# A MetaFormer block on eight cores: FFN input scaled on GpSimd, x units scaled on VectorE, one rstd for both, three-step stagger, border copies from two queues

### What is the reference?

```python
x = x + conv_ref(_ln_c(x), ...)          # x: (4, 96, 256, 256); _ln_c: layer norm over the 96 channels
t = _to_tokens(x)                        # every pixel is a token of 96 numbers
t = t + ffn_ref(_ln_t(t), W1, b1, W2, b2)
x = _from_tokens(t, x)

# conv_ref
V, QK = conv1x1(x, Wv, bv), conv1x1(x, Wqk, bqk)
attn = softmax((q * SCALE) @ k.T + bias + MASK)      # shifted windows of 8x8 pixels, 3 heads of 32
out = attn @ v
conv = depthwise 5x5 convolution of V, reflected borders, + bdw
return conv1x1(conv + out, Wp, bp)

# ffn_ref: inputs and weights rounded to fp8 (5 bits of exponent, 2 of mantissa), sums to fp16
y = qlinear(relu(qlinear(x, W1, b1)), W2, b2)        # 96 -> 384 -> 96
```

### Which lines change?

1. The FFN input t is centred and scaled into fp8 on GpSimd (two instructions) in place of VectorE.
2. All units beside the steps are scaled by VectorE, four instructions each, one step after they were measured. ScalarE and GpSimd scale none of them.
3. In step n, t of chunk c1 and unit n are measured together: one train of statistics, one addition of the two epsilons, one rstd over 8 columns in place of two over 4. The measuring now stands behind the row maximum on VectorE.
4. A unit is measured in step n, scaled in n + 1, turned and multiplied in n + 2, stored in n + 3. The loops have 25, 25, 30 and 22 steps.
5. SyncE and ScalarE issue 12 border copies each. The corner copies are 16, those of the first 24 channels ahead, and the first three groups of the convolution wait for that part alone.
6. VectorE stores all convolution groups; ScalarE stores none.

```diff
-                for c0 in range(0, C, CHUNK):
-                    a, n = SLOTS * c0 + NB, SLOTS * CHUNK - NB
-                    for to, of, shift in halo_copies():
-                        sp.dma_start(view(area, a, 16, (1, n), at=to), view(v_own, PAD + a + shift, 16, (1, n), at=of)
-                                     ).then_inc(s_halo[c0 // CHUNK], 16)
+                copy_borders(sp, 0)
...
+                act.wait_ge(s_ve, units_of(wrap))
+                copy_borders(act, 1)
...
                 def from_halo(g):
-                    if g == 0:
-                        pe.wait_ge(s_corners, 1)
+                    if g == 0 or c0 <= CHUNK <= c0 + n:
+                        pe.wait_ge(s_corners, 2 if g else 1)
...
-                    if g % 2:
-                        dve.wait_ge(s_cv[1], g // 2 + 1)
+                    dve.wait_ge(s_cv, g + 1)
...
+                    sources = []
+                    if c1 is not None:
+                        dve.wait_ge(s_t, c1 + 1)
+                        sources.append((0, t_ring[c1 % T_RING], 4))
+                    if in_range(n, nxt):
+                        dve.wait_ge(s_xin[n % XIN_RING], 16 * (n // XIN_RING + 1))
+                        sources.append((4, xin[n % XIN_RING], unit_of(n, nxt)[2]))
+                    if sources:
+                        measure(n % 3, sources, s_link, 2 * measured(n, nxt) - 2, s_stat)
...
+                    if in_range(n - 1, nxt):
+                        u = n - 1
+                        dve.wait_ge(s_rl, measured(u, nxt))
+                        for t in range(unit_of(u, nxt)[2]):
+                            last = normalise(u, t)
+                        last.then_inc(s_xn, 1)
...
+                    unit = unit_of(n, nxt)[2] if in_range(n, nxt) else 0
+                    if c1 is not None or unit:
+                        rstd(n % 3, 4 if c1 is None else 0, 4 + unit, measured(n, nxt))
                     if back is not None:
                         pool.wait_ge(s_oe, back + 1)
                         gp.tensor_tensor(o_s, o_s, conv_tile(back), ALU.add).then_inc(s_oa, 1)
+                    if c1 is not None:
+                        gp.tensor_tensor(tc, t_ring[c1 % T_RING], meanvar[:, n % 3, 0:4, 0:1].broadcast_to([128, 4, C]),
+                                         ALU.subtract).then_inc(s_tc, 1)
+                        pool.wait_ge(s_tc, c1 + 1)
+                        gp.tensor_tensor(h8[c1 % 2], tc, small[:, n % 3, 2, 0:4].unsqueeze(2).broadcast_to([128, 4, C]),
+                                         ALU.mult, saturate=False).then_inc(s_h8, 1)
```

More of the change, by code:

```diff
@@ L43 @@
 LAG = 2
-BY_POOL = 17
 STEPS = UN + LAG + 4
@@ L157, in build @@
         s_go = {e: sem(f"s_go_{e}") for e in ("pe", "act", "dve", "pool")}
-        s_corners_dma = sem("s_corners_copied")
+        s_corners_dma = [sem(f"s_corners_copied{k}") for k in range(2)]
         s_zt_row = sem("s_zt_row")
@@ L259, in channel_groups, with halo_copies, copy_borders @@
             return [(c, min(per, C - c)) for c in range(0, C, per)]
[L263 to L269, removed]
+        def halo_copies(w):
+            own, other, side = 64 * w, 64 * (1 - w), 1 if w else -1
+            yield own, own + LAST_ROWS, -NB
+            yield own + 16, own + FIRST_ROWS, NB
+            yield own + 32, other + OUTER, side
+        def copy_borders(eng, w):
+            for k in range(2):
+                eng.wait_ge(s_st[k], 16 * UN // 2)
+            for c0 in range(0, C, CHUNK):
+                a, n = SLOTS * c0 + NB, SLOTS * CHUNK - NB
+                for to, of, shift in halo_copies(w):
+                    eng.dma_start(view(area, a, 16, (1, n), at=to), view(v_own, PAD + a + shift, 16, (1, n), at=of)
+                                  ).then_inc(s_halo[c0 // CHUNK], 16)
         def corner_copies():
@@ L295, in load_x @@
                 if u >= XIN_RING:
[L296 to L302, removed]
+                    sp.wait_ge(s_xn, u + 1 - XIN_RING)
+                    if not beside:
+                        sp.wait_ge(s_xna, u + 1 - XIN_RING)
                 sp.dma_start(flat(xin[u % XIN_RING]), xr[band * UNITS + u]).then_inc(s_xin[u % XIN_RING], 16)
@@ L337, in body @@
                 for n in range(last_step(nxt)):
-                    if n >= 1 and in_range(n + XIN_RING - 1, nxt):
-                        load_x(band + 1, n + XIN_RING - 1, True)
+                    if n >= 2 and in_range(n + XIN_RING - 2, nxt):
+                        load_x(band + 1, n + XIN_RING - 2, True)
                     load, store = chunks(n + 1)[0], chunks(n)[4]
@@ L481, in body @@
                 pe.wait_ge(s_qk0_e, 1)
-                for e in range(2):
-                    pe.wait_ge(s_ce[e], (len(groups) + 1 - e) // 2)
+                pe.wait_ge(s_ce, len(groups))
                 scores()
@@ L765, in link, with measure @@
                 dve.wait_ge(s_setup_link, links[0])
-            def statistics(src, k, link_sem, base, eps, done, between=(None, None), n=4):
-                for t in range(n):
-                    last = v.bn_stats(stats[:, k, t, :], src[:, t, :])
+            def measure(k, sources, link_sem, base, done, between=(None, None)):
+                lo, hi = min(a for a, _, _ in sources), max(a + n for a, _, n in sources)
+                for a, src, n in sources:
+                    for t in range(n):
+                        last = v.bn_stats(stats[:, k, a + t, :], src[:, t, :])
                 last.then_inc(link_sem, 1)
                 dve.wait_ge(link_sem, base + 1)
-                for t in range(n):
+                for t in range(lo, hi):
                     last = v.bn_aggr(meanvar[:, k, t, :], stats[:, k, t, :])
@@ L854, in _ @@
             for u in range(UNITS):
-                unit(u, u > 0)
+                unit(u)
                 if u == 3:
@@ L888, in body @@
                     c0, c1, c2, c3, c4 = chunks(n)
-                    if c1 is not None:
-                        dve.wait_ge(s_t, c1 + 1)
-                        statistics(t_ring[c1 % T_RING], 3 + c1 % 2, s_tlink, 2 * c1, EPS_TOK, s_tst)
                     if n < UN:
@@ L994, in body @@
                         gp.tensor_copy(windows[:, WROWS - 1, :, a:b], windows[:, WROWS, :, a:b])
-                pool.wait_ge(s_corners_dma, 16 * 8 * (band + 1))
-                pool.sem_inc(s_corners, 1)
+                for k in range(2):
+                    pool.wait_ge(s_corners_dma[k], 16 * 8 * (band + 1))
+                    pool.sem_inc(s_corners, 1)
                 meet(pool, "pool")
@@ L1003, in body @@
                     c1, c4 = chunks(n)[1], chunks(n)[4]
-                    if c1 is not None:
-                        pool.wait_ge(s_tst, c1 + 1)
-                        rstd(3 + c1 % 2).then_inc(s_tr, 1)
                     if n < UN:
```

177 lines of the change are left out of this document (70 added, 107 removed).

### What did one profiled run look like?

One profiled execution on the slowest core, in us unless ns is written; L12 is line 12 of the kernel. 1 busy time (PEld: TensorE's weight loads), 2 busy tenths in 40 slices (PEclk: granted clock), 3 DMA queues, 4 the chain that ended last, 5 costly groups with the idle time before them and its releaser, 6 DMA issues. The chain is left out here.

```text
span 1214.4 us, 34644 instructions; the slowest of 8 cores (1203.9 to 1214.4 us)
## 1 busy us (share of the span) xinstructions
PE 853.5 (70%) x13965; PEld 665.0 (55%) x13965; DVE 707.5 (58%) x2412; ACT 646.2 (53%) x1291; POOL 545.8 (45%) x505
## 2 busy tenths in 40 slices
PE   0693489898846089888755368898875627788885
PEld 0663467676634077666643266566653426566663
DVE  0470048889862037888873005889885300389887
ACT  0182048777633037878644006978764400378874
POOL 3141037777743017767752104768773210145543
PEclk9998689889865599989875678989985567799986
DMA  9434511111112721112110641111111163011111
GB/s 288 117 91 70 97 44 52 54 41 61 60 33 49 118 50 54 48 41 61 60 46 27 97 70 54 42 54 61 47 55 53 33 100 67 15 28 42 41 41 53
DMA packets 39012, 76.36 MB, mean 63 GB/s; under 512 B 7168, under 2 KB 36040, under 8 KB 36672
## 3 DMA queue, kind: packets, MB, share of 16 engines
q1 hardware_dynamic: 36673, 59.65, 20.5%
q10 hardware_dynamic: 1152, 9.44, 2.4%
q0 software_dynamic: 1024, 5.01, 2.0%
HBM read 41.55 MB, written 12.58 MB: 45 GB/s over the span
## 5 line engine op out<-in xcount | busy, mean ns | idle before, releaser
L618 ACT ACTIVATE area<-ps 128x384 f32<-128x384 f32 (+4 forms) x449 | 227.4, 548 | 157.3 <-PE ps L589 63.0
L963 POOL TENSOR_TENSOR small<-small,power 128x4 f32<-128x4 f32 x157 | 189.1, 1204 | 196.9 <-DVE small L779 196.3
L618 ACT ACTIVATE kept<-ps 64x256 f32<-64x256 f32 (+3 forms) x384 | 187.8, 489 | 73.2 <-PE ps L573 30.6
L618 ACT ACTIVATE v_own<-ps 128x384 f32<-128x384 f32 (+5 forms) x152 | 81.2, 548 | 235.0 <-PE ps L469 217.8
L869 DVE COPY v_own<-ps 128x476 f32<-128x476 f32 (+2 forms) x29 | 18.8, 649 | 262.6 <-PE ps L469 262.6
L469 PE MATMUL ps<-area,conv_halo 64*64 64x68 f32 (+1 forms) x1536 | 62.3, 235 | 121.4 <-POOLq L996 121.4
L534 PE MATMUL ps<-area,w_s 96*128 96x512 f16 x192 | 82.5, 462 | 59.9 <-DVE area L901 57.2
L469 PEld LDWEIGHTS ps<-area,conv_halo 64*64 64x64 f32 x1536 | 55.7, 142 | 125.2 <-POOLq L996 122.0
L362 PE MATMUL ps<-ident_s,area 128*96 128x128 f32 x357 | 77.9, 358 | 61.5 <-DVE area L785 42.9
L1010 POOL TENSOR_TENSOR area<-area 128x768 f32<-128x768 f32 x64 | 94.9, 1483 | 51.4 <-DVE area L908 51.4
L370 PE MATMUL ps<-wv_s,win 97*64 97x96 f32 x1428 | 98.5, 292 | 25.7 <-ACT win L618 25.6
(11 more groups left out here) (73 smaller groups left out, 1730.4 us busy)
## 6 DMA issues: line engine op xcount, KB each, us to landing
kept<-in_xr SPq DMA_DIRECT2D x93, 192.0 KB, 2.4
area<-v_own SPq DMA_DIRECT2D x96, 151.9 KB, 6.3
area<-in_xw SPq DMA_DIRECT2D x64, 192.0 KB, 2.4
out<-area SPq DMA_DIRECT2D x64, 192.0 KB, 1.9
conv_own<-in_own ACTq DMA_DIRECT2D x4, 1536.0 KB, 17.1
area<-v_own POOLq DMA_DIRECT2D x32, 152.7 KB, 4.1
conv_halo<-in_halo ACTq DMA_DIRECT2D x4, 768.0 KB, 29.5
area<-in_pick SPq DMA_DIRECT2D x1, 480.0 KB
```

The costliest lines, as they stand in the source:

```text
L618: return nc.scalar.activation(o, i, ACT.Copy, scale=scale)
L963: return gp.tensor_tensor(small[:, k, 2, :], small[:, k, 1, :], power[:], ALU.pow)
```

### What were the times without the change?

| | |
|---|---|
| median of 3 runs | 1219.96 us (1218.73 to 1225.78) |
| profiled execution, its own time | 1216.18 us |
| span of its slowest core, first to last instruction | 1214.4 us (all cores: 1203.9 to 1214.4) |
| mean granted TensorE clock, all cores | 0.827 to 0.831 of full speed |
| 24 issues of border copies by SyncE in band 0 | 41.9 us |

### What was expected?

No engine was busy over 70%; corner copies bound the convolution, VectorE full steps, TensorE's waits late steps. 1216.2 - 24 (borders) + 7 (full steps) - 33 (late steps) = 1166, forecast 1170 us, 8-in-10 range 1112 to 1208.

### What happened to the run time?

New time over old: 0.948, so faster.

The changed kernel takes **1157.64 us** (median of 4 runs, 1150.78 to 1164.47) against 1219.53 us before on the same chip: ratio 0.948, 95% interval 0.941 to 0.955. The forecast was 1170 us. All three of its terms missed, one upwards and two downwards, as the profile shows.

What follows compares the result with a forecast made beforehand.

Steps and rivals of the forecast that it cites:

- Borders, -24 us: Convolution stage: three groups of borders run before the remaining corners land, 6 us a band, 24 us in all.
- If the last corners land at 137.6 as now: Convolution stage: condition that the last corners arrive no later than before, giving 5.9 us a band.
- Borders gain nothing, the corners landing last behind two queues: Rival, convolution stage: the border part brings no gain, 1194 us; chance 0.10.
- the pace of 60 GB/s at a share of 0.38: Convolution stage: DMA pace read while corners were under way, against 163 GB/s from 138 on.
- Full step, +0.2 us: Full steps: holds of VectorE's scalings outweigh its saved work, +0.2 us a step, +7 us in 33 steps.
- 8.75 forecast: Full step: VectorE's own work without holds, down from 10.82 to 8.75 us.
- 2.5 forecast: Full step: three scalings held by GpSimd's instructions, about 1.0 us for the first, 0.75 each for the next two.
- GpSimd as the bound, slower: Rival, full steps: GpSimd's new instructions stretch beside VectorE, 12.9 us a step, 1232 us; chance 0.10.
- about 20 us more in all: Full steps: cost if centring and scaling each take some 0.4 us longer on GpSimd, by the skill page's factor.
- Late steps, -33 us: Late steps: TensorE's unit work no longer waits for same-step scalings, about 11 us a band, 33 in three.
- 6.5 with hand-overs: Late steps 17 to 21: from one unit turn to the next 6.5 us in place of 8.50.
- Band 3, 0: Band 3, without units: no change, from -6 to +9 us.

Runs made afterwards that it cites:

- e1: Changed kernel with all 24 border copies issued by SyncE alone again and the 8 corner copies whole again: 1154.99 us, ratio 0.943.
- e2: Changed kernel, still with two queues for the border copies, but its corner copies whole (8 in place of 16): 1181.23 us, ratio 0.965.
- e3: Changed kernel with each corner copy in four pieces along the channels, 16 packets in place of 4: 1101.44 us, ratio 0.898.
- e5: Kernel before the change with one edit, each of its 8 corner copies in four pieces, 16 packets in place of 4: 1153.68 us, ratio 0.945.
- e9: Kernel before the change with each corner copy in two pieces along the channels, 8 packets: 1152.57 us, ratio 0.945.
- e6: Changed kernel with centring and fp8 scaling of the FFN input back on VectorE: 1147.50 us, ratio 0.939.

### Why the prediction came out as it did

- **Borders, -24 us: wrong, +3.6.** The step that failed is "If the last corners land at 137.6 as now", 38 us into the stage. With a second queue beside them they are there at 43 to 47 us, averaged over the cores (38 to 50 in single stages), and the rival "Borders gain nothing, the corners landing last behind two queues" describes it. e1 shows the part to be worth nought, and e2 splits that into +26 for the queue and -24 for the split. That the split gives by the medians the 24 forecast for it is in part chance, as its stages are 30 us shorter. The Trainium skill (DMA: Bandwidth & Descriptors, section Rules for kernel authors) says that spreading DMAs over the issuing engines doesn't help bandwidth; the runs agree, the second queue brought nothing and cost 26 us (e2 against e1). What the prediction misread is the pace of 60 GB/s at a share of 0.38: most engines stood idle with work issued. e3, e5 and e9 show the cause, the four packets of a corner copy, which I had named as a fact ("the corners, on 4 partitions each") and not costed.
- **Full step, +0.2 us: wrong in sign, -0.67** (100.0 to 94.0 us for nine). Bands 0 to 2 gained 17 us in all their steps, where +7 was forecast: 24 off. Even by its own figures the forecast should have been +0.4 (11.25 against 10.82), not +0.2. Three sizes were off besides. First the base: 10.82 was one of the shorter steps, the mean of before is 11.1. Second, VectorE's own work: 8.75 forecast, 10.41 - 0.87 - 1.25 = 8.3 measured. The measuring had taken 2.92 us by its starts (562.35 to 563.60 and 565.65 to 567.32, around) and now takes 2.17, so it gave 0.75 where I counted 0.53; the scalings take 0.95 in place of 1.10. Third, the holds: 2.5 forecast, 2.1 measured, of which 0.87 at a scaling and 1.25 at the relus. The longer rstd (1.65 us for 8 columns) let three scalings through before the addition began, and the forecast had only the bound for it. The mechanism was right, a VectorE scaling stands still while GpSimd adds, but its place was not: what was missing is that the relus, f16 from and to SBUF, are held as well. TensorE's clock is not behind the shorter steps, though the clock granted in the nine rose from 0.92 to 1.00: in bands 0 and 1 of e1, cores 2 and 3 were granted 0.87 to 0.89 and took 94.0 us, the other six 1.00 and took 93.8 to 93.9.
- **GpSimd as the bound, slower: no.** Centring and scaling kept 0.83 us each, and GpSimd has gaps in every full step. The Trainium skill (GPSIMD Engine Reference, section Engine selection) gives this work to VectorE, GpSimd being about 2x slower. GpSimd's own time for one was 0.83 us against 0.55 on VectorE (e6), 1.5 times, but the advice holds: on VectorE the two cost 0.94 us, on GpSimd 1.25 us of held relus (e6). The "about 20 us more in all" that the prediction drew from the page would be 26 by its own 0.4 us twice in 33 steps.
- **Late steps, -33 us: right in mechanism, too small by 15.** "6.5 with hand-overs" held where the first FFN matmul still runs (7.5 and 5.6 us in band 1); the steps behind it have 4.4 us and less. I had taken one length for all five. From one turn to the next, the last five distances of band 1 were 11.8, 8.5, 8.5, 8.0 and 6.6 us before, and are 7.5, 5.6, 4.4, 4.3 and 3.4 after. A part of the 15 us may be due to TensorE's clock, which the prediction left out here. In the late stretches 0.60 to 0.66 of full speed was granted before, and 0.66 to 0.80 after. Of the sixteen after in bands 0 and 1, the ten at 0.74 or more took 52.4 us on average, the six at 0.70 or less 54.6. My estimate, from a straight line through these stretches down to the clock of before, is about 10 us for the three bands; no run shows it by itself.
- **Band 3, 0: +2.** The nine full steps gained 2.7 us, of which the move to GpSimd had cost 0.9 (e6), and the first six lost 4.7. These go with the clock too: before, all cores took 47.6 to 47.9 us for them at 0.87 to 0.90; after, the four cores at 0.73 or 0.74 took 54.5 to 54.7, the two at 0.82 50.8, and the two at 0.84 49.6 and 49.7. The first three steps are as long as before. In the fourth TensorE waits 2.40 us for GpSimd's addition (L1001), behind the rstd that now stands ahead of it, where it had waited 1.56; on core 6, whose fourth step has 9.36 us in place of 7.21, the granted clock falls back to 0.50 right after this wait, and again for most of the sixth step. This is the sixth step before and after (columns as in the earlier trace rows):

```profile
1085.31:1094.67 9.36, 7.98 (x141) 5.82 (x137) 7.96 (x21) 8.50 (x17) 3.95 (x4) 1.00 0.08 23
```

```profile
1033.01:1045.60 12.59, 12.59 (x135) 8.69 (x133) 7.14 (x19) 7.51 (x15) 5.45 (x5) 0.56 0.06 17
```

  No run was made for it, so that the wait brings the fall is not shown.

So 1170 was near 1158 by luck: an error of +28 us in the borders stood against errors of 24 and 15 the other way.

### What carries over to other kernels?

When transfers are slow at a low share of the DMA engines, count the packets of each copy before counting queues: here a copy of long contiguous lines gave as many packets as it covers partitions (4 for a corner, 16 for a border), and cutting the corners' lines into pieces filled the engines. When work moves to GpSimd, price it on VectorE as well: here each of its additions, centrings and scalings stopped VectorE's scalings, relus, casts and centrings, which read and write SBUF, until it ended. Its rstd stopped none of them, and VectorE's statistics and reads of PSUM were not stopped. Read a step's length as a mean over all steps, not off one of them.

### What did the hardware show that was not expected?

- Copies of 4 packets on GpSimd's queue ran one at a time, those of 8 two at a time: stage 66 against 47 us for the same bytes, and no more gain at 16.
- GpSimd issued 12 copies of 16 packets in 6.96 us, and then stalled for 6.5 us and more until the first eight had landed; with 4 packets a copy 16 went in 8.40 us without a stop. The kernels set `dynamic_dma_scratch_size=1024`; no run tried another size.
- GpSimd's power costs by columns, the rows by their shape:

```profile
L951 POOL TENSOR_TENSOR small<-small,power 128x8 f32<-128x8 f32 x45 | 74.4, 1653 | 36.1 <-DVE small L769 36.1
L951 POOL TENSOR_TENSOR small<-small,power 128x4 f32<-128x4 f32 x59 | 63.7, 1080 | 59.4 <-DVE small L769 57.4
...
L951 POOL TENSOR_TENSOR small<-small,power 128x1 f32<-128x1 f32 x2 | 1.3, 626 | 12.5 <-DVE small L769 12.5
```

  1.65 us for 8, 1.08 for 4 and 0.63 for 1, about 0.15 us a column; and it does not hold VectorE up: beside it a scaling took its 0.32 us as alone (median of 984 on the eight cores of the changed kernel).
- A held VectorE instruction ends 0.06 to 0.15 us after GpSimd's: 506.35 after 506.29, 507.22 after 507.07, 508.13 after 507.98.
- The hold shows in the medians of the changed kernel, all cores, alone and beside one of GpSimd's elementwise instructions: unit scaling 0.32 and 0.83 us, relu 0.34 and 0.98, cast to fp8 0.96 and 1.54; but statistics 0.24 in both, and the bias addition that reads PSUM (L882) 0.55 in both.
